# The third norm applied behind the first graph product, with four pieces in step

### What is the reference?

```python
# x: [64 batches, 128 nodes, 128]; x2 is the output of the second norm
agg = einsum('nm,bmd->bnd', A_hat, x2)
h = relu(batchnorm(agg @ W1.T + b1, g1, be1))        # 256 wide
y = batchnorm(h @ W2.T + b2, g2, be2)
x3 = layernorm(x2 + y)                               # the third norm
h = relu(einsum('ts,bsh->bth', adj, x3 @ Wg0 + bg0))
h = relu(einsum('ts,bsh->bth', adj, h @ Wg1 + bg1))
for p in 1, 2, 3, 4:                                 # windows of p nodes
    last = lstm_last(Wih[p-1], Whh[p-1], bias[p-1], windows(h, p))
    h[:, p-1::p] = last
out = layernorm(x3 + h)
```

### What does the change do?

- The first batch norm's statistics are closed per half (hidden_sums), inside the drain's list; the addition of epsilon moves from GpSimd to VectorE, and mean and offset are formed in one operation less.
- In the first batch norm's stretch TensorE transposes the kept x2 (8 transposes), ScalarE copies it to x2_t (2 copies), TensorE forms the column mean of the first graph weight, VectorE subtracts it (wg_c), and the residual x2 is put into the sum banks ("kept").
- The first graph product is split: x2_t times wg_c ("ahead", while the second batch norm is closed) plus y_bn times wg_c ("u0"), in banks of its own. The centred weight takes the mean's place, and VectorE scales the product by the third norm's 1/std of each row and adds the bias.
- x3 itself is formed by GpSimd from a ScalarE copy of the sum (s_kept), is transposed at the start of LSTM pass 2 of each chain (turn_x3), and copied to x3_t by ScalarE ("xt").
- Fillers: CLOCK_DRAIN 6 to 2, CLOCK_BN 10 to 5, CLOCK_START 4 and CLOCK_SUM 2 to none, CLOCK_PASS 4 to 2 in both chains. Chains 0 and 1 swap their banks.

```diff
-        CLOCK_DRAIN, CLOCK_BN = 6, 10
+        CLOCK_DRAIN, CLOCK_BN = 2, 5
...
-            ("hidden_stats_0", 14), ("hidden_stats_1", 14), ("hidden_stats_0", 15), ("hidden_stats_1", 15))
+            ("hidden_stats_1", 14), ("hidden_stats_0", 15), ("hidden_sums", 0), ("hidden_stats_1", 15),
+            ("hidden_sums", 1))
...
+        def bn_sums_dve(dve, at, stats, bias):
+
+            dve.bn_aggr(bn_fin[:, at, 0:2], stats).then_inc(bn_sums[at], 1)
+            dve.wait_ge(bn_sums[at], 1)
+            dve.tensor_scalar(bn_fin[:, at, 2:3], bn_fin[:, at, 1:2], EPS, None, ALU.add).then_inc(bn_eps[at], 1)
+            dve.scalar_tensor_tensor(bn_tmp[:, at:at + 1], bn_fin[:, at, 0:1], -1.0, bias, ALU.mult, ALU.subtract) \
+               .then_inc(bn_mean[at], 1)
+
+        def bn_apply_dve(dve, at, gain, offset):
+
+            dve.wait_ge(bn_rstd[at], 1)
+            dve.tensor_tensor(bn_fin[:, at, 4:5], bn_fin[:, at, 3:4], gain, ALU.mult).then_inc(bn_gain[at], 1)
+            dve.wait_ge(bn_mean[at], 1)
+            dve.wait_ge(bn_gain[at], 1)
+            dve.scalar_tensor_tensor(bn_fin[:, at, 5:6], bn_fin[:, at, 4:5], bn_tmp[:, at:at + 1], offset,
+                                     ALU.mult, ALU.add).then_inc(bn_ready[at], 1)
...
         def second_layer_scalar(act):
-            act.wait_ge(bn_dve, BN1_OPS)
-
+            for half, src in enumerate(X2T_BANKS):
+                act.wait_ge(x2t_mm, half + 1)
+                act.copy(x2_t[:, half * T:(half + 1) * T], src[:]).then_inc(x2t_out, 1)
...
         def second_layer_tensor(pe):
+            pe.wait_ge(x2_kept, OWN_G)
+            pe.wait_ge(g_lo, len(pieces))
+            for half, out in enumerate(X2T_BANKS):
+                for b in range(GB):
+                    mm = pe.transpose(out[:, b * N:(b + 1) * N], xres[:, half * GB + b, :], ident[:])
+                mm.then_inc(x2t_mm, 1)
             pe.wait_ge(rest_loaded, 16 * REST_LOADS)
-            keep_clock(pe, bank[7], CLOCK_BN)
+            pe.wait_ge(mean_set, 1)
+            pe.matmul(S1[:, 0:D], mean_w[:], wg[:, 0, :], start=True, stop=True).then_inc(wg_mean, 1)
+
+            def kept(out, tokens):
+                pe.matmul(out[:, 0:T // 2], ident[:], xres[:, tokens, :].rearrange("p b d -> p (b d)"), start=True, stop=False)
+
+            kept(PTB, slice(0, 2))
+            pe.wait_ge(h_out, len(pieces) * HID)
+            kept(YB, slice(4, 6))
+            pe.wait_ge(x2t_out, 2)
+            kept(OB, slice(2, 4))
+            kept(ZB, slice(6, 8))
+            keep_clock(pe, bank[0], CLOCK_BN)
...
-        CLOCK_PASS = {(1, 0): 0, (2, 0): 4, (2, 1): 4}
+        CLOCK_PASS = {(2, 0): 2, (2, 1): 2}
...
-            ("kept", 2), ("kept", 0), ("kept", 1), ("sum", 0), ("sum", 1), ("sum", 2), ("kept", 3), ("xt", 0),
-            ("sum", 3), ("xt", 1), ("u0", 0), ("u0", 1), ("xt", 2), ("v0", 0), ("v0", 1), ("xt", 3), ("u0", 2),
-            ("u1", 0), ("u0", 3), ("u1", 1), ("v0", 2), ("v0", 3), ("v1", 0), ("u1", 2), ("u1", 3), ("v1", 1),
-            ("v1", 2), ("v1", 3), ("input0", 0), ("input1", 0), ("input0", 1), ("input0", 2), ("input1", 1),
+            ("ahead", 0), ("ahead", 1), ("ahead", 2), ("ahead", 3), ("sum", 0), ("sum", 1), ("u0", 0), ("sum", 2),
+            ("u0", 1), ("sum", 3), ("u0", 2), ("u0", 3), ("v0", 0), ("v0", 1), ("u1", 0), ("u1", 1), ("v1", 0),
+            ("v0", 2), ("v1", 1), ("v0", 3), ("u1", 2), ("u1", 3), ("v1", 2), ("v1", 3), ("input0", 0), ("input1", 0),
+            ("input0", 1), ("input0", 2), ("input1", 1),
...
         TAIL_ACT = (
-            ("ybn", 0), ("ybn", 1), ("ybn", 2), ("ybn", 3), ("xt", 0), ("xt", 1), ("xt", 2), ("v0", 0), ("xt", 3),
-            ("v0", 1), ("v0", 2), ("v0", 3), ("v1", 0), ("v1", 1), ("v1", 2), ("v1", 3), ("gates0", 0),
-            ("tanh0", 0), ("gates1", 0), ("gates0", 1), ("tanh1", 0), ("tanh0", 1), ("gates1", 1), ("tanh1", 1),
+            ("ybn", 0), ("ybn", 1), ("ybn", 2), ("ybn", 3), ("sigmoid", 0), ("s2", 0), ("s2", 1), ("s2", 2), ("v0", 0),
+            ("s2", 3), ("v0", 1), ("v0", 2), ("v1", 0), ("v1", 1), ("v0", 3), ("v1", 2), ("v1", 3), ("gates0", 0),
+            ("tanh0", 0), ("gates1", 0), ("xt", 0), ("gates0", 1), ("tanh1", 0), ("xt", 1), ("tanh0", 1), ("gates1", 1), ("tanh1", 1),
...
         TAIL_DVE = (
-            ("stats", 0), ("stats", 1), ("stats", 2), ("x3", 0), ("x3", 1), ("stats", 3), ("x3", 2), ("u0", 0),
-            ("u0", 1), ("x3", 3), ("u0", 2), ("u1", 0), ("u0", 3), ("u1", 1), ("u1", 2), ("u1", 3), ("cell0", 0),
+            ("stats", 0), ("stats", 1), ("stats", 2), ("stats", 3), ("u0", 0), ("u0", 1), ("u0", 2), ("u0", 3), ("u1", 0),
+            ("u1", 1), ("u1", 2), ("u1", 3), ("cell0", 0),
...
+            def turn_x3(st):
+
+                need(pe, x3_done, (st.a + 1) * CHAIN // CB)
+                for b in range(CHAIN):
+                    mm = pe.transpose(st.banks[F_][:, b * N:(b + 1) * N], xres[:, st.a * CHAIN + b, :], ident[:])
+                mm.then_inc(xt_mm, 1)
...
                     need(pe, lstm_w_loaded, 16)
-                    need(pe, v1_out, (st.a + 1) * CHAIN // CB)
+                    need(pe, s2_out, PIECES)
+                    need(pe, mv2, OWN)
+                    need(pe, v1_out, CHAIN // CB if st.a == 0 else PIECES)
                 elif st.first:
                     need(pe, gate_out[st.a], st.gates_before)
                     keep_clock(pe, st.banks[F_], CLOCK_PASS.get((st.p, st.a), 0))
+                    if st.p == 2:
+                        turn_x3(st)
                     need(pe, h_full[st.a], st.s)
...
+                elif stage == "u0":
+                    need(dve, u0_mm, i + 1)
                     need(dve, rs2, i + 1)
                     for b in range(CB):
-                        op = dve.tensor_scalar(xres[:, i * CB + b, :], piece_bank(i)[:, b * D:(b + 1) * D],
-                                               ln2_mv[:, i, b, 0:1], ln2_rs[:, i, b:b + 1], ALU.subtract, ALU.mult)
-                    op.then_inc(x3_done, 1)
...
+                        at = slice(b * D, (b + 1) * D)
+                        op = dve.scalar_tensor_tensor(u0[:, i, at], graph_bank(i)[:, at], ln2_rs[:, i, b:b + 1],
+                                                      row_bias[:, 1, :], ALU.mult, ALU.add)
+                    op.then_inc(u0_out, 1)
```

More of the change, by code:

```diff
@@ L41 @@
 WORK_B = BUFS_B * HID * T
-WORK_C = 5192
+WORK_C = 6216
 MASKED = -1.0e30
@@ L136, in build @@
         xres = sb("xres", [N, OWN, D])
+        x2_t = sb("x2_t", [D, OWN_TOKENS])
+        mean_w = sb("mean_w", [D, D])
+        wg_c = sb("wg_c", [D, D])
         wide = (wide0, wide1)
@@ L477, in build @@
             ("attention_out", 57), ("max", 61), ("attention_scale", 58), ("probs_low", 59), ("attention_out", 58),
[L478 to L483, removed]
[6 rows of a table removed]
+            ("second_sum", 12), ("attention_scale", 59), ("x2_stats", 12), ("attention_out", 59), ("probs_low", 60),
+            ("max", 62), ("x2_moments", 12), ("max", 63), ("x1_stats", 14), ("x1_moments", 14),
+            ("attention_scale", 60), ("probs_low", 61), ("attention_out", 60), ("hidden_stats_0", 9), ("agg_low", 11),
+            ("attention_scale", 61), ("attention_out", 61), ("probs_low", 62), ("x1_stats", 15),
+            ("attention_scale", 62), ("x1_moments", 15), ("attention_out", 62), ("probs_low", 63), ("second_sum", 13),
[7 rows of a table added]
+            ("hidden_sums", 1))
         DRAIN_POOL = (
@@ L538, in build @@
         lstm_w_loaded = sem("lstm_w_loaded")
-        bn_eps, bn_rstd, bn_dve = sem("bn_eps"), sem("bn_rstd"), sem("bn_dve")
+        bn_sums, bn_eps, bn_mean, bn_rstd, bn_gain, bn_ready = (
+            [sem(f"{n}{at}") for at in range(HID + 1)]
+            for n in ("bn_sums", "bn_eps", "bn_mean", "bn_rstd", "bn_gain", "bn_ready"))
         relu_done, mlp_mm, y2_stat = sem("relu_done"), sem("mlp_mm"), sem("y2_stat")
[L542 to L568, removed]
@@ L569, in build @@
-        BN1_OPS, BN2_OPS = HID + 3, 5
+        mean_set, x2t_mm, x2t_out, wg_mean, wg_centred = map(sem, (
+            "mean_set", "x2t_mm", "x2t_out", "wg_mean", "wg_centred"))
+        X2T_BANKS = (OB, ZB)
+        def bn_sums_dve(dve, at, stats, bias):
[4 more added lines that the diff above has]
+               .then_inc(bn_mean[at], 1)
@@ new lines, in bn_apply_dve, with bn_rstd_pool @@
+        def bn_apply_dve(dve, at, gain, offset):
[5 more added lines that the diff above has]
+                                     ALU.mult, ALU.add).then_inc(bn_ready[at], 1)
+        def bn_rstd_pool(pool, at):
+            pool.wait_ge(bn_eps[at], 1)
+            pool.tensor_tensor(bn_fin[:, at, 3:4], bn_fin[:, at, 2:3], neg_half[:, 0:1], ALU.pow).then_inc(bn_rstd[at], 1)
@@ L571, in second_layer_vector, with hidden_sums @@
+        def hidden_sums(dve, k):
+            dve.wait_ge(h_stat, G * HID - HID + 1 + k)
+            bn_sums_dve(dve, k, bn_stats1[:, k, :, :].rearrange("p g s -> p (g s)"), zero_wide[:, 0:1])
```

(112 more changed lines are left out.)

7 lines of the change are left out of this document (removed), and 11 rows, old and new, of the table DRAIN_DVE.

### What did one profiled run look like?

The page is one execution under the profiler, slowest core; times in us unless marked ns, Lnnn a source line. Parts: engine busy times, 40 slices in busy tenths (PEclk is TensorE's granted clock), DMA queues, the critical chain, the costliest instruction groups (busy, mean ns, idle before and its releaser), DMA issues.

```text
span 368.3 us, 9449 instructions; the slowest of 8 cores (365.9 to 368.3 us)
## 1 busy us (share of the span) xinstructions
PE 347.3 (94%) x2802; PEld 293.4 (80%) x2808; DVE 294.5 (80%) x1415; ACT 301.6 (82%) x757; POOL 223.2 (61%) x360
## 2 busy tenths in 40 slices
PE   8888979999999999999999999899879997999994
PEld 3556868899999999999999989889644445868994
DVE  7479889899999999999999999886755446457766
ACT  2287978899999999999999999896859844577774
POOL 5238888879888878979788878889500004000132
PEclk9999999999999999999999999999999999999998
DMA  3869566262664644636447336100007000000001
GB/s 93 202 138 240 142 172 152 64 152 69 151 140 104 161 99 106 158 93 151 113 120 175 85 89 141 34 0 4 1 2 228 0 0 2 0 2 2 0 2 57
DMA packets 20132, 33.53 MB, mean 91 GB/s; under 512 B 4209, under 2 KB 5618, under 8 KB 19954
## 3 DMA queue, kind: packets, MB, share of 16 engines
q1 hardware_dynamic: 19586, 32.22, 34.9%
q10 hardware_dynamic: 496, 0.72, 0.8%
HBM read 11.43 MB, written 0.52 MB: 32 GB/s over the span
## 4 chain that ended last, share of the span: by engine, by line
PE 81%; ACT 6%; DVE 5%; issue 3%; DMA 1%; SPq 1%; POOL 1%; POOLq 0%; DVEq 0%; ACTq 0%
PE bank L1181 19%; PE bank L1208 10%; PE bank L1282 8%; PE bank L1217 8%; PE bank L622 8%; PE bank L832 6%; PE bank L1249 5%; PE bank L848 3%; PE bank L95 3%; PE bank L1321 3%; PE bank L1234 3%; PE bank L1231 2%; PE bank L809 2%; ACT work_a L1423 2%; ACT work_a L1415 2%
## 5 line engine op out<-in xcount | busy, mean ns | idle before, releaser
L1423 ACT ACTIVATE work_a<-work_a 128x128 f32<-128x128 f32 x256 | 81.8, 402 | 1.6 <-DVE work_a L1588 1.6
L1588 DVE CUSTOM_DVE_ANT_0 work_a<-bank,mask 128x128 f32<-128x128 f32 x256 | 58.2, 286 | 2.8 <-issue 2.8
L1208 PE MATMUL bank<-w_l,work_a 128*128 128x128 f32 x384 | 53.6, 278 | 0.0
L1208 PEld LDWEIGHTS bank<-w_l,work_a 128*128 128x128 f32 x384 | 49.3, 191 | 1.2 <-ACT work_a L1384 0.2
L1282 PE MATMUL bank<-k_head,q_pairs 128*128 128x256 f32 x256 | 43.4, 293 | 3.4 <-issue 2.0
L1378 ACT ACTIVATE probs_hi<-bank 128x512 f16<-128x512 f32 x64 | 38.5, 601 | 8.1 <-PE bank L1217 7.9
L1510 DVE SCALAR_TENSOR_TENSOR probs_lo<-bank,probs_hi 128x512 f16<-128x512 f32 x64 | 43.6, 681 | 1.1 <-ACT probs_hi L1378 1.0
L1217 PE MATMUL bank<-ident,work_a 128*128 128x128 f32 x256 | 39.0, 275 | 2.6 <-DVE probs_lo L1510 1.2
L1282 PEld LDWEIGHTS bank<-k_head,q_pairs 128*128 128x128 f32 x256 | 35.6, 189 | 5.9 <-issue 3.4
L1217 PEld LDWEIGHTS bank<-ident,work_a 128*128 128x128 f32 x256 | 29.7, 140 | 7.0 <-ACT work_a L1423 2.5
L1684 POOL TENSOR_TENSOR work_a<-work_a,neg_half_wide 128x4 f32<-128x4 f32 (+1 forms) x34 | 33.2, 978 | 2.7
(11 more groups left out here) (188 smaller groups left out, 999.3 us busy)
## 6 DMA issues: line engine op xcount, KB each, us to landing
k_head<-k_parts SPq DMA_DIRECT2D x64, 128.0 KB, 2.5
q_pairs<-q_parts SPq DMA_DIRECT2D x62, 128.0 KB, 2.3
work_a<-in_xt SPq DMA_DIRECT2D x16, 256.0 KB, 3.3
work_a<-in_x SPq DMA_DIRECT2D x16, 256.0 KB, 3.2
k_head<-k_parts SPq DMA_DIRECT2D x60, 64.0 KB, 2.0
lstm_w<-in_lstm_w SPq DMA_DIRECT2D x1, 2048.0 KB, 10.1
out<-fin SPq DMA_DIRECT2D x2, 192.0 KB, 2.2
k_head<-k_parts ACTq DMA_DIRECT2D x4, 64.0 KB, 2.9
```

Of the source, the lines that this page charges most:

```text
L1208: mm = pe.matmul(z_bank(y)[:, b * D:(b + 1) * D], agg3[:, b % 2, k * N:(k + 1) * N], w_l1[:, k, :], start=(k == 0), stop=(k == 2))
L1423: e = act.activation(scores[:, b % 2, cols], scores[:, b % 2, cols], ACT.Exp, bias=neg_max[:, b % 2, h:h + 1], scale=-1.0)
L1588: op = dve.tensor_tensor_reduce(scores[:, b % 2, cols], (S0, S1)[b % 2][:, cols], mask[:], -1.0, 3.0e38, ALU.add, ALU.min, neg_max[:, b % ...
```

### How fast was the old version?

| what | value |
|---|---|
| median of 3 runs | 371.26 us |
| the profiled execution, its own time | 370.0 us |
| its span on the slowest core | 368.3 us (cores 365.9 to 368.3) |
| busy: PE, DVE, ACT, POOL | 94%, 80%, 82%, 61% |
| 264.5 to 274.5 (first batch norm), 10.0 us: PE, DVE, ACT | 7.85, 7.18, 5.71 us |
| 274.5 to 304.2 (second layer), 29.7 us: PE, DVE, ACT | 29.18, 13.19, 23.14 us |
| 304.2 to 308.7 (second batch norm, sums), 4.5 us: PE, DVE, ACT | 3.57, 2.02, 3.11 us |
| 308.7 to 319.8 (third norm, graph layers), 11.1 us: PE, DVE, ACT | 9.94, 7.20, 4.28 us |
| 319.8 to 325.3 (first LSTM step of both chains), 5.5 us: PE, DVE, ACT | 5.45, 1.64, 4.44 us |
| 325.3 to 368.3 (the rest), 43.0 us: PE, DVE, ACT | 37.89, 28.18, 29.07 us |
| granted TensorE clock in these stretches | 1.00; 0.96 in the last |

### What was expected?

Limits in turn: VectorE, GpSimd and ScalarE behind the second-layer matmuls, VectorE alternating with TensorE in the graph layers, TensorE in the LSTM. Sum 2.1 + 0.1 - 1.4 = 0.8 us gained: 370.4 us, range 368.4 to 372.6.

### What happened to the run time?

Run time went down by 0.86%.

With the change the kernel takes 367.85 us (median of 6 runs) against 371.02 us before (median of 6): a ratio of 0.9914 with a 95% interval of 0.9889 to 0.9939, so 2.3 to 4.1 us faster. One of the six runs of after took 393.13 us, with a mean granted clock of 0.89 on cores 4 to 7 against 0.99 and more on the others; it is left out of the ratio. The profiled execution took 368.16 us, its slowest core, core 5, spanned 366.4 us.

The account below looks back on a forecast made before the run.

Parts of the forecast that it names:

- Losses: LSTM: x3 transposes between passes cost 0.8 us, second x3_t copy ahead of chain 0's tanh 0.6 us; 1.4 us lost.
- about 0.86 us each time: Between LSTM passes: four x3 transposes per chain, against fillers shrinking from four to two; 0.4 us each, 0.8 us lost.
- The other part: LSTM: the second x3_t copy on ScalarE ahead of chain 0's tanh makes TensorE wait 0.6 us.
- Third norm, graph layers and second batch norm: Norm's application leaves the chain's front, scalings follow all statistics; with the shorter second batch norm about 2.1 us gained.
- The order of events: Graph layers: all four rounds of statistics, then eight VectorE scalings, then u1, v1 and the last piece's products.
- the layout: Graph layers: first y_bn piece at 305.85, statistics 306.6 to 310.1, scalings until 312.9, last products until 317.8.
- First batch norm: In two halves it readies ScalarE 0.4 us sooner, but other work holds TensorE until about 275; 0.1 us gained.
- The way to slower: Graph layers: without fillers TensorE idles about 1.5 us near 310, its clock falls, about 373.5 us; chance of slower 0.18.

### Why was the prediction wrong?

The forecast was 370.4 us, no change beyond 0.5% as the likeliest case, range 368.4 to 372.6 us. Measured were 367.85 us against 371.02 us before, ratio 0.9914 (0.9889 to 0.9939): faster, and under the range. The places of gain and loss were right; three terms of the sum, which gave 0.8 us gained where the stretches of the trace add up to 2.83 us, were mis-sized, all to the same side: the losses by 0.95 us, the third norm with the second batch norm by 0.66 us, the first batch norm by 0.42 us.

**The main cause of the outcome** is the stretch from the first y_bn piece (the output of the second batch norm, on ScalarE) to the first LSTM product: 14.33 us before, 11.72 us after, 2.61 us of the 2.83 us that all stretches add up to. Before, the third norm was applied, transposed, copied, multiplied and given its bias, over VectorE, TensorE, ScalarE, TensorE and VectorE again, before TensorE could begin v0; now the product runs beside the statistics, and one scaling follows them. With only a stand-in for the transposes and their copy put back between 1/std and the product, in lists reordered for it, the stretch took 13.64 us, 1.92 us longer. So this round trip is enough to lose most of the gain; what the reordering alone costs, and what x3 on VectorE and the separate bias cost, was not tried. The dropped fillers have a share, and it is bounded: in the kernel before, with eight fillers ahead of the first sum and none between the sums, where it has twelve around them, the stretch took 13.47 us, 0.86 us less, at the same granted clock. The other 1.75 us come from the rest of the change: the new split, and with it the sum of the last piece, which before stood behind the first transposes (its statistics began 5.95 us behind y_bn before, 3.68 us after). These two were not parted. Within the new order, the part of the product formed ahead is worth 1.06 us (12.78 us with it behind the sums and fillers in its place). These shares overlap and are not to be added.

**Losses, predicted 1.4 us, measured 0.45 us.** This is the step that failed worst, "about 0.86 us each time" for four transposes of x3. 0.86 us is what four f32 matmuls of 128 columns take, which leave two records each. A transpose leaves one: four took 0.44 us in the chain of waits, and two fillers with four transposes 0.87 us, as much as the four fillers before (0.86 us). The predicted 0.8 us of TensorE time were nothing. The trace of before had the row: the third norm's two transposes of a piece are two records in its timeline (at 310.17), and the two sums of a piece four (at 310.88). The other part, chain 0's tanh behind the second copy of x3_t, was seen rightly and priced at 0.6 us; the stretch up to the first hidden product grew by 0.33 us and the rest by 0.12 us, and with the tanh ahead of the copy 0.41 us of these 0.45 us came back.

**Third norm, graph layers and second batch norm, predicted 2.1 us, measured 2.76 us (2.61 and 0.15).** The order of events was right: all four rounds of statistics, then the scalings. What failed most is where the layout begins: it puts the first y_bn piece at 305.85, which is 0.28 us later than the 305.57 of before, though the same forecast has the second batch norm 0.3 us shorter. By the measured 0.15 us it belongs at 305.42, and this misplaced start is 0.43 us of the 0.66 us. The layout behind it, 11.95 us from y_bn to the LSTM, came within 0.23 us of the measured 11.72 us, but by errors that cancelled: the first statistics began 1.40 us behind y_bn and not 0.75 us, the four rounds took 2.97 us and not 3.5 us (307.32 to 310.29 on core 5), the eight scalings 2.39 us and not 2.8 us (310.29 to 312.68), and the rest 4.96 us for 4.9 us. The second batch norm brought half of what was predicted: with the addition of epsilon on VectorE the time from the end of the aggregation to GpSimd's power fell only from 0.35 to 0.27 us, and from the power to ScalarE from 0.61 to 0.55 us, as the last VectorE operation there takes 0.22 us and its predecessor took 0.16 us.

**First batch norm, predicted 0.1 us, measured 0.52 us.** The forecast let TensorE be busy with transposes, kept sums and fillers until about 275. The price of a transpose bears on this too: the eight transposes took 0.88 us (271.20 to 272.08), where two records each would have been about 1.7 us. In the trace of after, TensorE's fillers end at 275.27, ScalarE's first activation ends around 275.4, and the first product starts at 275.47 on a core that is 1.03 us behind the one shown of before (its last hidden activation ends at 271.44 and not at 270.41); set back by these 1.03 us, its fillers end at 274.24 and not at 275. So TensorE was free just in time. On ScalarE's side these rows of before and the chain of after show why it is faster:

```profile
271.40 1.04 DVE L546 BATCH_NORM_AGGREGATE bn_fin<-bn_stats 128x2 f32<-128x96 f32 x2
...
274.10 6.45 ACT L605 ACTIVATE work_b<-wide,bn_fin 128x512 f32<-128x512 f32 x9 [3.69 <-DVE bn_fin L557]
```

```profile
272.68 0.61 DVE bn_stats L1630
...
273.32 0.60 DVE bn_fin L553
...
274.60 0.82 ACT work_b L620
```

GpSimd is not in it: the power of the first half (what ScalarE needs first) ran beneath the second half's statistics, and 0.69 us after the last aggregation ended (273.91) ScalarE begins; before, it was 1.66 us. Which part of the change of this norm brings how much was not tried apart.

**The way to slower**, a lower clock near 310 for want of fillers, did not come true: TensorE stood idle 0.47 us ahead of v0 and not 1.5 us, and the granted clock was 1.00 on all cores from 300 to 322. The danger is real all the same. With the early product moved behind the sums and no filler, TensorE waited 3.37 us, seven of eight cores showed 0.50 to 0.57 in their lowest 2 us, the stretch took 14.40 us as a median, and the ratio to the kernel before was 1.0007 (0.9983 to 1.0031). With the product there and eight fillers in its old place the stretch took 12.78 us on all cores at a clock of 1.00. So the early product took the fillers' place; the forecast counted it neither as that nor as the 1.06 us that its early place is worth.

The sum by the measured terms: 0.52 + 0.15 + 2.61 - 0.33 - 0.12 = 2.83 us.

### What carries over to other kernels?

If what comes next behind a norm needs only a product of its output, let the product run beside the statistics and scale its rows afterwards (x3 itself was formed off the chain here, on GpSimd): what counted here were the hops between engines that left the chain behind the statistics, as the busy times of the engines stayed nearly the same (TensorE 347.3 and 346.4 us). Useful work that can be formed early was the better filler here, since it held the clock and shortened what followed; before fillers are dropped, look at the granted clock of every core, as here half of them held it in the very execution in which the others lost it. Price a transpose and a matmul by their records in the trace, one by one, before a sum is built on them.

### What did the runs show that was not expected?

- An f32 transpose of 128 columns leaves one record and takes TensorE about 0.11 us of its time (four in 0.44 us); an f32 matmul of the same shape leaves two and takes about 0.22 us (the sums of a piece, four records, 0.45 us in the chain).
- After an equal wait of TensorE (3.37 us) in one execution, seven cores ran at a lower granted clock and one did not. Their stretches, of the same instructions, took 12.77 us to 15.49 us; with fillers that held the clock all eight took 12.78 us.
- With undisturbed clocks, stretches of 10 to 35 us agree between eight cores within 0.05 us, while whole spans in one execution differ by 2.4 to 4.0 us. Changes of 0.1 us, that no comparison of times can show here, are plain in the distance of two rows.
